# Counts of eight steps copied out of two PSUM banks at a time, in a graph network on one core

## What was changed

ACT copies twice as much with one instruction: the counts of eight steps, 928 elements for each partition, out of two neighbouring banks, into runs of eight instead of four. TensorE signals every eight matmuls instead of every four, waits for copies ahead of every eight, and the values of the semaphores follow. The one-hots get a new axis, `HB // HQ`, which is 16 // 16 = 1, so that their layout stays as it was; they are made through a new function, `onehots`. The first one-hots, made once ahead of the groups, are 16 columns wide instead of 14, with zeros behind.

```diff
@@ ACT, group_of_steps @@
-                    for r in range(4):
-                        act.wait_ge(s_stb, 32 * g + 4 * n + r + 1)
+                    for r in range(2):
+                        act.wait_ge(s_stb, 16 * g + 2 * n + r + 1)
                         if n % 4 == 0 and r == 0 and live(1):
                             act.wait_ge(s_blk, 2 * g + h - 1)
-                        i0 = n % 4 * HB + 4 * r
-                        nc.scalar.copy(acc[h].rearrange("p j (s i) -> p j s i", s=WN)[:, :, :, i0:i0 + 4],
-                                       bank(r, 4 * CW).rearrange("p (u j s) -> p j s u", u=4, s=WN)).then_inc(s_acc, 1)
+                        i0 = n % 4 * HB + 8 * r
+                        nc.scalar.copy(acc[h].rearrange("p j (s i) -> p (j s) i", s=WN)[:, :, i0:i0 + 8]
+                                       .rearrange("p c (a u) -> p c a u", a=2),
+                                       ps[:, 1024 * r:1024 * r + 1024].rearrange("p (a n) -> p a n", a=2)[:, :, 0:4 * CW]
+                                       .rearrange("p a (u c) -> p c a u", u=4)).then_inc(s_acc, 1)
@@ DVE @@
+            def onehots(to, ids, vals):
+
+                n, w = vals.shape[0], ids.shape[1]
+                return v.tensor_tensor(to, ids.unsqueeze(1).to_broadcast([n, HB // HQ, w, HQ]),
+                                       vals.rearrange("p (q i) -> p q i", i=HQ).unsqueeze(2).to_broadcast([n, HB // HQ, w, HQ]),
+                                       ALU.is_equal)
@@ DVE, group_of_steps @@
                     if live(1) or n > 1:
-                        dve.wait_ge(s_stb, 32 * g + 4 * n - 4)
-                    for to, ids, f in ((oh[:, b, :, :], iota_hi[:, :, :], 0),
-                                       (ol[:, b, 0:J * WN, :], iota_r[:, 0:J * WN, :], 1),
-                                       (ol[:, b, J * WN:CW, :], iota_r[:, J * WN:CW, :], 2)):
-                        last = v.tensor_tensor(to, ids, keys[:, f, n * HB:n * HB + HB].unsqueeze(1)
-                                               .to_broadcast([P, ids.shape[1], HB]), ALU.is_equal)
+                        dve.wait_ge(s_stb, 16 * g + 2 * n - 2)
+                    for to, ids, f in ((oh[:, b, :, :, :], iota_hi[:, :, :], 0),
+                                       (ol[:, b, :, 0:J * WN, :], iota_r[:, 0:J * WN, :], 1),
+                                       (ol[:, b, :, J * WN:CW, :], iota_r[:, J * WN:CW, :], 2)):
+                        last = onehots(to, ids, keys[:, f, n * HB:n * HB + HB])
@@ TensorE @@
             def multiply_block(b, h, live):
 
-                pe.wait_ge(s_acc, 16 * b + 16)
+                pe.wait_ge(s_acc, 8 * b + 8)
@@ TensorE, group_of_steps @@
-                    for r in range(4):
+                    for r in range(2):
                         if live(1) or n > 0:
-                            pe.wait_ge(s_acc, 32 * g + 4 * n + r - 3)
-                        for c in range(4 * r, 4 * r + 4):
-                            last = nc.tensor.matmul(bank(r)[:, c % 4 * CW:c % 4 * CW + CW], oh[:, b, :, c], ol[:, b, :, c],
+                            pe.wait_ge(s_acc, 16 * g + 2 * n + r - 1)
+                        for c in range(8 * r, 8 * r + 8):
+                            last = nc.tensor.matmul(bank(c // 4)[:, c % 4 * CW:c % 4 * CW + CW], oh[:, b, c // HQ, :, c % HQ],
+                                                    ol[:, b, c // HQ, :, c % HQ],
                                                     start=True, stop=True)
                         last.then_inc(s_stb, 1)
```

More of the change, by code:

```diff
@@ L50 @@
 HB = 16
+HQ = 16
 NHB = NCH // HB
@@ L145, in gnn_kernel @@
         lower = sb("lower", [P, P])
-        iota_hi = sb("iota_hi", [P, P, HB], f16)
-        iota_r = sb("iota_r", [P, CW, HB], f16)
+        iota_hi = sb("iota_hi", [P, P, HQ], f16)
+        iota_r = sb("iota_r", [P, CW, HQ], f16)
         ones16 = sb("ones16", [P, 1], bf16)
@@ L183, in gnn_kernel @@
         crow = [sb(f"crow{n}", [P, P]) for n in range(2)]
-        oh = sb("oh", [P, 2, P, HB], f16)
-        ol = sb("ol", [P, 2, CW, HB], f16)
+        oh = sb("oh", [P, 2, HB // HQ, P, HQ], f16)
+        ol = sb("ol", [P, 2, HB // HQ, CW, HQ], f16)
         fst = sb("first_targets", [CP, CK])
         fst_k = sb("first_steps", [CP, CK])
-        fst_g = sb("first_groups", [CP, CK])
-        fst_u = sb("first_places", [CP, CK])
+        fst_g = sb("first_groups", [CP, HB])
+        fst_u = sb("first_places", [CP, HB])
         chunk_n = sb("chunk_numbers", [CP, CK])
@@ L587, in _ @@
             loose = {"allow_small_or_imprecise_dtypes": True}
-            nc.gpsimd.iota(iota_hi[:, :, :], [[1, P], [0, HB]], base=1, channel_multiplier=0, **loose)
-            nc.gpsimd.iota(iota_r[:, 0:J * WN, :], [[1, J * WN], [0, HB]], base=0, channel_multiplier=0, **loose)
-            nc.gpsimd.iota(iota_r[:, J * WN:CW, :], [[1, T * WN], [0, HB]], base=0, channel_multiplier=0, **loose)
+            nc.gpsimd.iota(iota_hi[:, :, :], [[1, P], [0, HQ]], base=1, channel_multiplier=0, **loose)
+            nc.gpsimd.iota(iota_r[:, 0:J * WN, :], [[1, J * WN], [0, HQ]], base=0, channel_multiplier=0, **loose)
+            nc.gpsimd.iota(iota_r[:, J * WN:CW, :], [[1, T * WN], [0, HQ]], base=0, channel_multiplier=0, **loose)
             nc.gpsimd.iota(chunk_n[:, :], [[1, CK]], base=0, channel_multiplier=CK, **loose)
@@ L975, in step_onehots @@
                 link(v.tensor_scalar(fst_k[:, :], fst[:, :], -float(ahead), None, ALU.add))
[L976 to L979, removed]
+                link(v.tensor_scalar(fst_g[:, 0:CK], fst_k[:, :], 1.0 / P, -(P - 1) / (2.0 * P), ALU.mult, ALU.add))
+                link(v.tensor_scalar(fst_g[:, 0:CK], fst_g[:, 0:CK], ROUND, None, ALU.add))
+                link(v.tensor_scalar(fst_g[:, 0:CK], fst_g[:, 0:CK], ROUND, None, ALU.subtract))
+                link(v.scalar_tensor_tensor(out=fst_u[:, 0:CK], in0=fst_g[:, 0:CK], scalar=-float(P), in1=fst_k[:, :],
                                             op0=ALU.mult, op1=ALU.add))
[L981 to L985, removed]
+                link(v.tensor_scalar(fst_u[:, 0:CK], fst_u[:, 0:CK], 1.0, None, ALU.add))
+                onehots(oh[0:CP, b, :, :, :], iota_hi[0:CP, :, :], fst_u[:, :])
+                onehots(ol[0:CP, b, :, 0:NGRP, :], iota_r[0:CP, 0:NGRP, :], fst_g[:, :]).then_inc(s_foh, 1)
             dve.wait_ge(s_fst, 16)
@@ L994, in _ @@
             link(v.memset(fst[0:1, 0:1], -1.0))
+            v.memset(fst_u[:, :], 0.0)
+            link(v.memset(fst_g[:, :], 0.0))
             for ahead in range(2):
@@ L1027, in count_sources @@
                 since(dve, s_hist, s - 1)
[L1028 to L1031, removed]
+                onehots(oh[:, b, :, :, :], iota_hi[:, :, :], hi_s[:, bass.ds(s * HB, HB)])
+                last = onehots(ol[:, b, :, 0:J, :], iota_r[:, 0:J, :], lo_s[:, bass.ds(s * HB, HB)])
                 last.then_inc(s_oh, 1)
@@ L1344, in _ @@
                 for c in range(CK):
-                    last = nc.tensor.matmul(bank(1)[:, ahead * P:ahead * P + NGRP], oh[0:CP, ahead, :, c],
-                                            ol[0:CP, ahead, 0:NGRP, c], start=c == 0, stop=c == CK - 1)
+                    last = nc.tensor.matmul(bank(1)[:, ahead * P:ahead * P + NGRP], oh[0:CP, ahead, c // HQ, :, c % HQ],
+                                            ol[0:CP, ahead, c // HQ, 0:NGRP, c % HQ], start=c == 0, stop=c == CK - 1)
             last.then_inc(s_fmk, 1)
@@ L1363, in count_sources @@
                 for c in range(HB):
-                    last = nc.tensor.matmul(bank(0, J), oh[:, b, :, c], ol[:, b, 0:J, c],
+                    last = nc.tensor.matmul(bank(0, J), oh[:, b, c // HQ, :, c % HQ], ol[:, b, c // HQ, 0:J, c % HQ],
                                             start=is_at(s, 0) and c == 0,
```

## The computation

```python
def _L0_gnn_ref(x, edge_src, edge_dst, w1, b1, w2, b2):
    out_deg = segment_sum(ones, edge_src, num_segments=N)
    in_deg = segment_sum(ones, edge_dst, num_segments=N)
    norm = rsqrt(out_deg[edge_src] * in_deg[edge_dst])   # 1 where the product is 0
    agg = segment_sum(x[edge_src] * norm[:, None], edge_dst, num_segments=N)
    h = gelu(agg @ w1 + b1)
    return h @ w2 + b2
# reference(): x = x + L0(relu(layernorm(x))), then likewise L1 (edge MLP and
# segment_max), L2 (weighted mean), L3 (two relational convolutions, 8 types)
```

## Baseline

| what | value |
|---|---|
| time, median of 3 runs | 11595.64 us (11591.99 to 11596.81) |
| profiled execution: time, span | 11591.6 us, 11589.8 us |
| TensorE (PE) busy, share of the span | 4586.7 us, 40% |
| DVE busy | 3771.5 us, 33% |
| ACT busy | 1966.0 us, 17% |
| GpSimd (POOL) busy | 6473.3 us, 56% |
| groups of steps | about 312 to 1915 us |
| in 600 to 1900 us: PE, DVE, ACT busy | 1274.2, 634.7, 561.1 of 1300 us |
| granted TensorE clock in 600 to 1900 us | 0.66 of full |

### One profiled run, no edit

One profiled execution on the slowest core, in us unless ns is written; L12 is line 12 of the kernel. 1 busy time (PEld: TensorE's weight loads), 2 busy tenths in 40 slices (PEclk: granted clock), 3 DMA queues, 4 the chain that ended last, 5 costly groups with the idle time before them and its releaser, 6 DMA issues.

```text
span 11589.8 us, 101463 instructions
## 1 busy us (share of the span) xinstructions
PE 4586.7 (40%) x22234; PEld 3357.1 (29%) x22234; DVE 3771.5 (33%) x7727; ACT 1966.0 (17%) x5089; POOL 6473.3 (56%) x6682
## 2 busy tenths in 40 slices
PE   6999997455555553112111141111211321111211
PEld 5677776344444442111111121111111111111110
DVE  8544444444454544112211221111211211111212
ACT  0444443233332331000000010000000100000000
POOL 3000001666666665666666656666666566666666
PEclk9666666555565655555555565555555555555555
DMA  6000000333333332222222222222222222222222
GB/s 246 11 7 8 8 8 22 79 90 89 88 91 89 89 92 56 56 56 58 58 58 57 58 85 55 56 56 58 58 58 56 85 57 57 57 59 56 59 58 56
DMA packets 486732, 724.66 MB, mean 63 GB/s; under 512 B 145901, under 2 KB 196205, under 8 KB 483790
## 3 DMA queue, kind: packets, MB, share of 16 engines
q0 software_dynamic: 213664, 226.58, 11.3%
q1 hardware_dynamic: 145430, 232.21, 6.4%
q10 hardware_dynamic: 127584, 265.22, 6.0%
HBM read 418.52 MB, written 304.93 MB: 62 GB/s over the span
## 4 chain that ended last, share of the span: by engine, by line
another core or an unknown queue 44%; PE 20%; issue 19%; DVE 9%; POOL 2%; DVEq 2%; ACT 1%; DMA 1%; SPq 1%; ACTq 0%; POOLq 0%
PE ps L1426 9%; PE ps L1398 4%; PE ps L1548 3%; DVE scn L1188 2%; DVE shared L1168 1%; PE ps L1518 1%; DVE idx L1155 1%; POOL gat L698 1%; PE ps L1488 1%; POOL big L708 1%; DVE shared L1166 1%; PE ps L1365 1%; DMA flags<-keep_and_type_rows 1%; DVE shared L1174 1%
## 5 line engine op out<-in xcount | busy, mean ns | idle before, releaser
L698 POOL DMA_INDIRECT gat<-node_table,idx x3128 | 3001.3, 959 | 1624.6 <-issue 955.0
L698 POOL DMA_INDIRECT gat<-typed_table,idx x3128 | 2998.3, 959 | 1577.3 <-issue 930.8
L1548 PE MATMUL ps<-ident,scn 128*128 128x128 f32 x3136 | 1030.5, 430 | 5245.3 <-DVE scn L1188 3620.5
L1188 DVE TENSOR_TENSOR_SCAN scn<-flags,scn,ps 128x256 f32<-128x256 bf16 x1176 | 876.2, 745 | 5240.7 <-remote 4506.0
L1548 PEld LDWEIGHTS ps<-ident,scn 128*128 128x128 f32 x3136 | 553.7, 227 | 5653.1 <-issue 5651.8
L784 ACT COPY dmp<-ps 128x256 f32<-128x256 f32 x1568 | 586.4, 374 | 6394.4 <-remote 4615.5
L1426 PE MATMUL ps<-ol,oh 128*128 128x116 f16 x4864 | 1097.3, 398 | 2.9 <-DVE ol L1125 2.9
L1518 PE MATMUL ps<-ident,gat 128*128 128x128 f32 x3136 | 964.1, 409 | 187.0 <-DVE gat L1158 97.7
L1426 PEld LDWEIGHTS ps<-ol,oh 128*128 128x128 f16 x4864 | 713.1, 149 | 307.4 <-issue 3.3
L1518 PEld LDWEIGHTS ps<-ident,gat 128*128 128x128 f32 x3136 | 558.6, 207 | 309.1 <-issue 247.6
L1125 DVE TENSOR_TENSOR oh<-iota_hi,step_keys 128x2048 f16<-128x2048 f16 x304 | 372.4, 1225 | 811.2 <-PE ps L1426 809.8
(11 more groups left out here) (265 smaller groups left out, 5306.0 us busy)
## 6 DMA issues: line engine op xcount, KB each, us to landing
scan_rows<-dmp ACTq DMA_DIRECT2D x784, 256.0 KB
flags<-keep_and_type_rows SPq DMA_DIRECT2D x980, 128.0 KB
spread_table<-tsl ACTq DMA_DIRECT2D x101, 576.0 KB, 16.5
shared<-spread_table SPq DMA_DIRECT2D x196, 288.0 KB
gat<-node_table,idx POOLq DMA_INDIRECT x3128
gat<-typed_table,idx POOLq DMA_INDIRECT x3128
typed_table<-shared SPq DMA_DIRECT2D x20, 1280.0 KB
big<-scan_rows,end_i POOLq DMA_INDIRECT x200
```

The costliest lines, as they stand in the source:

```text
L698: nc.gpsimd.indirect_dma_start(gat[:, k, g // ST, g % ST, :], None, table[:, :], bass.IndirectOffsetOnAxis(ap=idx[:, k, g:g + 1], axis=0)) ...
L1188: v.tensor_tensor_scan(scn[:, 1 - b, :], kept, values, scn[:, b, SH - 1:SH], ALU.mult, op).then_inc(s_scan, 1)
L1548: last = nc.tensor.transpose(bank(2 + b1)[:, g * P:g * P + P], by_edge(scn[:, b1, :], g), ident[:, :])
```

## Expected

The prediction took TensorE's count matmuls to bound the groups of steps, with ACT off the path. It summed 11596 us + 14 for the longer wait before the keys' transposes - 2 for hidden waits = about 11608 us, range 11583 to 11632.

## Timing with the edit

Run time stayed within half a per cent, up by 0.23%.

The kernel after took 11619.0 us (median of 21 runs, 11613.49 to 11626.39), the kernel before 11594.7 us (median of 21, 11581.43 to 11598.36): a ratio of 1.0023, with a 95% interval from 1.0016 to 1.0030. The profiled execution after took 11614.5 us, its span is 11612.7 us, 22.9 us more than before.

What follows compares the result with a forecast made beforehand.

Steps and rivals of the forecast that it cites:

- The bound: In the 38 groups of steps, about 350 to 1915 us, TensorE bounds; its count matmuls idled 2.9 us, ACT waited some 880.
- The waits on TensorE: At count matmuls, halved semaphore waits and signals seem hidden already: copies begin 0.87 us apart across batches too; 2 us gained.
- The rival on the faster side: Each of 608 waits and signals taken from TensorE frees 50 ns: 30 us, about 11580 us; faster by over 0.2%: 0.11.
- The copy: ACT's copy of 928 elements takes about 0.92 us, done before TensorE returns to its banks, some 0.8 us to spare.
- The slow-side rival: A copy hopping between banks takes over 1.7 us and stalls TensorE in every batch; slower by over 0.2%: 0.13.
- The gap: Before each group's transposes of the next keys, the wait for ACT grows by 0.38 us, times 37: +14 us.
- + 14 - 2 for hidden waits: Last step of the sum: 11596 us, plus 14 for the keys' wait, minus 2 for hidden waits, about 11608 us.
- slower by over 0.2%: Outcome for the whole kernel's time: more than 0.2% above the kernel before; chance 0.13.
- within 0.2%: Outcome for the whole kernel's time: at most 0.2% from the kernel before; chance 0.76.

## Looking back

### Why the prediction was right, and what its sum left out

**The main cause.** The change made the kernel 24.3 us slower (11619.0 against 11594.7 us) because one of sixteen copies in each group of steps stands on TensorE's path. TensorE transposes the next keys after batch 1, and must wait until ACT has taken this group's second half of the keys out of the same bank; ACT does that behind its last copy of counts of that batch. That copy went from 546 to 932 ns, and the gap from 0.86 to 1.25 us, 37 times. With that copy alone split back into two of four steps the kernel took 11589.7 us beside 11588.8 of the kernel before; with all copies of four steps and a useless copy of 384 elements ahead of the keys the stage grew by 23.2 us, as with the change, and the kernel by 20.3 us.

**The bound was read rightly.** The forecast took TensorE as the limit of the stage, since its count matmuls had idled 2.9 us and ACT had waited for it 880 us. After the change the count matmuls still idled 2.9 us, and the 96 us that ACT saved in all brought nothing.

**The waits on TensorE were hidden, as argued.** With half the waits and signals the 4864 count matmuls took 1096.4 us against 1097.3. The rival on the faster side, a bubble of 50 ns at each of 608 waits, would have taken 30 us off; at most 0.9 us were seen.

**The copy was sized rightly.** From two shorter copies the forecast was 0.92 us for 928 elements; it took 0.932 us, 0.83 ns for each element added. The Trainium skill's page "ScalarE: Activation LUTs", section "Step-by-step: what each stage is for", has 0.833 ns for an element; the trace agrees (386 ns more for 464 elements more). The slow-side rival, a copy that hops between banks and takes 1.7 us, did not come.

**The gap was sized rightly: +14 us forecast, +14.3 measured** (32.0 to 46.3 us).

**The term that was missing is the clock.** The sum ended at +12 us, 11608 us; the time was 11619.0, +24.3 us. That is inside the range of 11583 to 11632, but 0.21 to 0.23% above before: of the three outcomes it is "slower by over 0.2%", which had a chance of 0.13 against 0.76 for "within 0.2%". Nothing in the forecast sized the range by the clock, its rivals being a bubble at each wait and a stalling copy; that the range covered the clock's part was luck. The step that failed is the one from the gap to the end, "+ 14 - 2 for hidden waits": it held all busy time fixed, and the 2 us to be gained were at most 0.9. In fact 10.3 us came on top, 6.1 in the block matmuls (those that multiply a block of 64 steps with the node features) and 4.2 in the transposes of keys, with equal numbers of each.

What changed is which of these matmuls met half the granted clock. Transposes: before, every third group had its three at full speed, after none. Block matmuls: of 3750 in the stage, 1715 started at half speed before and 1783 after, and such a matmul follows the one ahead by 160 ns instead of 83, so these 68 account for some 5 of the 6.1 us (an estimate). The views of the transposes' line (duration in ns, least, median and most) show it at the single instruction, before and then after:

```profile
L1389 PE MATMUL ps<-ident,gat x76: 272/421/422, 308.4 to 1836.1; 128*128 128x128 f32 x76
```
```profile
L1398 PE MATMUL ps<-ident,gat x76: 417/421/421, 307.5 to 1856.0; 128*128 128x128 f32 x76
```

And in the kernel of four steps whose keys were copied one batch earlier, so that TensorE never waited there:

```profile
L1389 PE MATMUL ps<-ident,gat x76: 270/271/417, 308.3 to 1792.1; 128*128 128x128 f32 x76
```

Such a transpose takes 271 ns at full speed and 421 at half; without the gap nearly all are at full speed.

That the clock's part goes with the gap is shown: the useless copy alone brought it, with 18 half-speed stretches of 17.1 us instead of 12, and the split copy took it away, with 12. How a gap does it is open. The long stretches are not the whole reason: without any gap there were none within the stage, and yet the block matmuls were as slow as after the change. In the window from 308 to 1930 us, the kernel before and then the one of four steps with early keys:

```profile
L1398 PE MATMUL ps<-big 128*128 128x192 bf16 x1900 | 230.6, 301 | 0.0
L1398 PE MATMUL ps<-big,shared 128*128 128x192 bf16 x1900 | 225.0, 296 | 0.0
```
```profile
L1398 PE MATMUL ps<-big 128*128 128x192 bf16 x1900 | 232.9, 302 | 0.0
L1398 PE MATMUL ps<-big,shared 128*128 128x192 bf16 x1900 | 228.9, 298 | 0.0
```

That is 455.6 and 461.8 us. Where the full-speed stretches fall in the loop decides, and it can turn out either way.

**What the gap costs beside its idle time.** Taking away 32.0 us of gap shortened the stage by 42.6 us (1590.9 to 1548.3) and the kernel by 38.9 us. Of the other 10.6 us the clock's two parts partly cancel: the transposes took 8.8 us less, the block matmuls 6.2 us more. Some 6.5 us are TensorE running empty: from the start of the last count matmul to the transposes passed, without the idle time, 0.39 us where TensorE waited and 0.21 where it did not, 37 times. The last 1.6 us are other count matmuls. This cost stands in both kernels of the comparison, so it is no part of the 24 us.

### What to carry to other kernels

Merging instructions of an engine that is off the path saved nothing here, and made its last instruction longer: look for each place where the bounding engine waits for what comes behind that last one, since there the whole added length is paid. Such a wait may be removed by order alone; here one index (the keys copied in batch 0 instead of 1) took 0.34 to 0.36% off the kernel before, more than the merged copies cost. Where the granted clock takes turns between two levels, a short gap of the bounding engine can shift which work meets the higher one, so idle times alone do not give the change in time: here 14.3 us of gap came with 23.2 us of stage.

### What the runs showed of the hardware

- TensorE's granted clock alternated even where it never waited. In the kernel of four steps whose keys were copied one batch earlier it was at full speed (2.4 GHz) 6.8 us and at half (1.2 GHz) 13.7 us, in turn, from 340 to 1850 us. The Trainium skill's page "TensorE: Matmul & The Clock Gate", section "What's actually happening", gives 2.4 GHz as the state of a busy TensorE; this trace does not agree, TensorE being busy all 1510 us of that window at a mean granted clock of 0.67.
- The clock and the loop fell into step. Apart from the first groups, they took 43.5, 41.5 and 41.2 us in turn before, 43.7 and 41.7 us after, and without the gap 41.0 us each, just twice a full-speed and a half-speed stretch (20.5 us).
- The count matmuls did not feel the clock: they followed each other every 218 ns (the median) at either level, while the block matmuls did every 83 ns at full and 160 ns at half. The operands of the count matmuls are read with a stride of 32 bytes; that this is the reason was not tested.
- The scatter of the slot rows on GpSimd's queue took 1.13 us where ACT's last copy was of four steps and 1.64 us in the three kernels where it was of eight, which start it some 0.4 us later. The page after has it so (mean ns over all 76):

```profile
L667 POOL DMA_INDIRECT slot_sums<-dmp,slot_index x76 | 123.3, 1622 | 983.2 <-ACT dmp L823 975.5
```

 In the timeline after, it starts at 755.46 us, 0.19 us after a one-hot instruction of DVE, which has 0.80 us to go; before, at 707.86 us, when the one-hot instruction that is running has 0.28 us to go. In both it ends about 0.85 us behind the end of that instruction, and so in all six kernels: 73 of the 76 scatters start beside a running one-hot instruction and end 0.84 to 0.88 us behind it. The gathers of rows for the next keys (`gat`) show the same: with early keys they start when a one-hot instruction has 0.66 us to go and take 1.52 us, after the change they start beside none and take 0.99 us. The Trainium skill's page "SBUF — State Buffer", section "🔬 SBUF: two separate sides", says that DVE and GpSimd share a port pair as an exclusive lock, held by whichever starts first for its whole instruction, and by a DVE instruction with two SBUF inputs only against a GpSimd one that reads SBUF. The rows are in line with the waiting; that the scatter's issue reads SBUF, as that rule would need, no run shows. It cost nothing, since the queue is idle 983 us there.
